# Every second block of x transposed by DMA, the split of t moved to GpSimd, and two reloads issued ahead of the stores of G

### What does this kernel compute?

```python
Bx = jnp.einsum('bni,bri->bnr', x, B[adapter_ids])        # t in the kernel
x  = x + jnp.einsum('bnr,bor->bno', Bx, A[adapter_ids])
dW = jnp.einsum('i,ijk->jk', scale * wscale, wq.astype(f32)) + jnp.dot(scale, wzp.astype(f32))
W  = weight + dW
db = jnp.einsum('i,ij->j', scale * bscale, bq.astype(f32)) + jnp.dot(scale, wzp.astype(f32))
out = x + jnp.einsum('bsi,oi->bso', x, W) + bias + db
```

### What was edited?

In the main stage blocks 2, 4, ..., 22 (11 of 24) are no longer transposed on TensorE. ScalarE writes the scaled block's high part as float16, VectorE the low part, and ScalarE issues two transposing DMAs (each 128x2048 float16, from SBUF to SBUF) and, behind them, the load of the next block; TensorE waits for their landing before the block's t. The split of t in the main stage goes from VectorE to a copy by ScalarE and six steps of GpSimd, which stand ahead of GpSimd's work on the tiles of the block. SyncE issues the loads of batch 0's first two blocks ahead of the stores of G's second half.

```diff
-        BY_DMA = ()
+        BY_DMA = tuple(range(2, MAIN, 2))
...
-                return [(late, 0.1, "x_abs"), (late, 6.5, "x_pow2"), (late, 7, "x_scaled")]
+                return [(late, 0.3, "x_abs"), (late, 6.5, "x_pow2"), (late, 7, "x_scaled")]
...
-            return [(late, 0.1, "x_abs"), (late, 6.5, "x_pow2"), (late, 7, "x_high"), (late, 11, "x_low")]
+            return [(late, 0.3, "x_abs"), (late, 6.5, "x_pow2"), (late, 7, "x_high"), (late, 11, "x_low"), (late + 1, 2, "x_send")]
...
+            for slot in range(2):
+                sp.wait_ge(kept[slot], 32 * KEPT_EACH)
+            def load_back(j):
+                sp.wait_ge(tile_done, P4_N0 + (j - 1) * COLS + 1)
+                sp.dma_start(xt[:, j % 2].rearrange("p s k c -> p (s k c)"), xt_dram[j]).then_inc(back_in[j % 2], 16)
+                sp.dma_start(t_t[:, j % 2, :], tt_dram[j]).then_inc(back_in[j % 2], 16)
+            for j in range(2):
+                load_back(j)
             for c in range(HALF // TILE):
                 store_g(sp, STEPS + c, slice(HALF + c * TILE, HALF + (c + 1) * TILE),
                         half_parts(c), g_out[c])
             for c in range(HALF // TILE):
                 sp.wait_ge(g_out[c], 16 * G_STORES)
-            for slot in range(2):
-                sp.wait_ge(kept[slot], 32 * KEPT_EACH)
-            for j in range(PER_BATCH):
...
+            for j in range(2, PER_BATCH):
+                load_back(j)
...
+                t_parts(FIRST + j, j % PER_BATCH)
                 for c in range(COLS):
                     store_tile(out_v[FIRST + j, :, c * TILE:(c + 1) * TILE], MAIN_N0 + 2 * j + c, c, slice(c * TILE, (c + 1) * TILE))
...
+            def x_send(j):
+                act.wait_ge(x_lo_ok, sum(n <= j for n in BY_DMA))
+                act.wait_ge(tile_done, MAIN_N0 + 2 * (j - 2) + 3)
+                act.wait_ge(kept[j % 2], 32 * (1 + j // 2))
+                for part, own in enumerate((x_high, x_low[:])):
+                    act.dma_start_transpose(out=xt[:, j % 2, part], in_=own).then_inc(xt_in[j % 2], 16)
+                if j + 1 < MAIN:
+                    load_x(FIRST + j + 1)
...
                         if kind == "t_parts":
-                            t_parts(FIRST + i, i % PER_BATCH)
                             dve.tensor_copy(x_inv[:, FIRST + i:FIRST + i + 1], x_sc[:, i % PER_BATCH, 1:2])
```

More of the change, by code:

```diff
@@ L293, in x_steps @@
             if j not in BY_DMA:
-                return [(late, 0.1, "x_abs"), (late, 6.5, "x_pow2"), (late, 7, "x_scaled")]
+                return [(late, 0.3, "x_abs"), (late, 6.5, "x_pow2"), (late, 7, "x_scaled")]
             if early(j):
-                return [(late - 1, 11.5, "x_abs"), (late, 0.5, "x_pow2"), (late, 1, "x_high"), (late, 5, "x_low")]
-            return [(late, 0.1, "x_abs"), (late, 6.5, "x_pow2"), (late, 7, "x_high"), (late, 11, "x_low")]
+                return [(late - 1, 11.5, "x_abs"), (late, 0.5, "x_pow2"), (late, 1, "x_high"), (late, 5, "x_low"), (late, 11, "x_send")]
+            return [(late, 0.3, "x_abs"), (late, 6.5, "x_pow2"), (late, 7, "x_high"), (late, 11, "x_low"), (late + 1, 2, "x_send")]
         main_steps = [[] for _ in range(SLOTS)]
@@ L435, in _ @@
                         load_weight(i[0] + 1, v_nat[:], main_group[kind, i] + 1)
[L436 to L443, removed]
             sp.wait_ge(wq_used, 2 * ROWS * PIECES)
@@ L451, in _ @@
                 sp.wait_ge(g_out[c], 16 * G_STORES)
-            for slot in range(2):
-                sp.wait_ge(kept[slot], 32 * KEPT_EACH)
-            for j in range(PER_BATCH):
-                sp.wait_ge(tile_done, P4_N0 + (j - 1) * COLS + 1)
-                sp.dma_start(xt[:, j % 2].rearrange("p s k c -> p (s k c)"), xt_dram[j]).then_inc(back_in[j % 2], 16)
-                sp.dma_start(t_t[:, j % 2, :], tt_dram[j]).then_inc(back_in[j % 2], 16)
+            for j in range(2, PER_BATCH):
+                load_back(j)
             def part(blk, first):
@@ L533, in store_tile, with t_parts @@
                 pool.dma_start(dst, own).then_inc(out_free[parity], 16)
-            def t_parts(q):
+            def t_parts(q, x_scale_slot):
                 thrice = t_f[:].rearrange("p (u r) -> p u r", u=1).to_broadcast([P, 3, RANK])
@@ L542, in t_parts @@
                 pool.wait_ge(x_scale, q + 1)
-                pool.tensor_copy(t_st[:, 6 * RANK:STACK], x_sc[:, q, 0:1].to_broadcast([P, 3]))
+                pool.tensor_copy(t_st[:, 6 * RANK:STACK], x_sc[:, x_scale_slot, 0:1].to_broadcast([P, 3]))
                 pool.wait_ge(t_steps, T_POOL * q + 1)
@@ L570, in _ @@
                 if kind == "t_parts":
-                    t_parts(i)
+                    t_parts(i, i)
                 elif kind == "v_parts":
@@ L715, in x_hi, with t_copy @@
                 hi(g, bank, dst[:, 0, m * GROUP:(m + 1) * GROUP, :])
+            def t_copy(q):
+                if q:
+                    act.wait_ge(t_steps, T_POOL * (q - 1) + 1)
+                act.wait_ge(t_done, q + 1)
+                act.activation(t_both[:], t_ps, ACT.Copy).then_inc(t_copied, 1)
             def tt_copy(q, slot):
@@ L798, in _ @@
                 elif kind == "t_copy":
[L799 to L802, removed]
+                    t_copy(i)
                 elif kind == "tt":
@@ L843, in main @@
                             x_to_high(i)
+                        elif kind == "x_send":
+                            x_send(i)
+                        elif kind == "t_parts":
+                            t_copy(FIRST + i)
                         elif kind == "tt":
@@ L1010, in v_lo @@
                 lo(g, bank, vt[half][:, 1, ks, bass.ds(o, P)], vt[half][:, 0, ks, bass.ds(o, P)])
[L1012 to L1028, removed]
             def g_parts(n, bank, whole, rest, parts):
```

### What does the profiler show before the change?

One profiled execution on the slowest core, in us unless ns is written; L12 is line 12 of the kernel. 1 busy time (PEld: TensorE's weight loads), 2 busy tenths in 40 slices (PEclk: granted clock), 3 DMA queues, 4 the chain that ended last, 5 costly groups with the idle time before them and its releaser, 6 DMA issues.

```text
span 1649.7 us, 22735 instructions
## 1 busy us (share of the span) xinstructions
PE 1492.6 (90%) x8946; PEld 845.5 (51%) x8946; DVE 966.1 (59%) x1578; ACT 529.0 (32%) x832; POOL 371.1 (22%) x539
## 2 busy tenths in 40 slices
PE   0347898899999999999999995999999999999996
PEld 0336787777555555555555552444444444444442
DVE  2797676813554646454554637758566566666650
ACT  1464422223435343434435321212222222222220
POOL 2034353542111111111112110112212121222211
PEclk9757999999999999999999997999999999999998
DMA  8887788874676768585676723122222222232210
GB/s 253 285 321 279 274 299 312 285 294 162 220 258 230 253 214 280 193 281 213 227 264 224 257 90 107 58 106 87 97 80 83 91 83 79 87 98 97 93 64 25
DMA packets 91434, 301.12 MB, mean 183 GB/s; under 512 B 19657, under 2 KB 23195, under 8 KB 80192
## 3 DMA queue, kind: packets, MB, share of 16 engines
q1 hardware_dynamic: 60272, 188.00, 34.2%
q10 hardware_dynamic: 14768, 70.13, 11.4%
q0 software_dynamic: 16288, 41.55, 7.1%
HBM read 226.05 MB, written 73.18 MB: 181 GB/s over the span
## 4 chain that ended last, share of the span: by engine, by line
PE 78%; DMA 8%; DVE 5%; ACT 3%; issue 3%; POOL 1%; DVEq 1%; POOLq 0%; SPq 0%; ACTq 0%
PE acc L1389 32%; PE tr L1454 18%; PE acc L1454 13%; PE acc L1373 5%; PE tr L1288 5%; DMA wq_sb<-in_wq 5%; ACT xf L668 2%; PE g_ps L1306 1%; DVE v_nat L980 1%; PE misc L1315 1%; DMA half<-in_lora_a 1%; PE tr L1460 1%; DVE half L980 1%; DMA g_st<-xf 1%; PE acc L1394 1%
## 5 line engine op out<-in xcount | busy, mean ns | idle before, releaser
L1389 PE MATMUL acc<-vt,xt 128*128 128x512 f16 x2304 | 524.2, 379 | 0.0
L1389 PEld LDWEIGHTS acc<-vt,xt 128*128 128x128 f16 x2304 | 222.3, 98 | 233.5
L980 DVE SCALAR_TENSOR_TENSOR v_nat<-wq_sb,coef,v_nat 128x1024 f32<-128x1024 int32 x192 | 239.7, 1282 | 14.7 <-DMA wq_sb<-in_wq 14.4
L531 POOL TENSOR_TENSOR out_sb<-out_sb,v_inv 128x512 f32<-128x512 f32 (+1 forms) x88 | 89.3, 1015 | 646.8 <-ACT out_sb L733 646.7
L960 DVE TENSOR_TENSOR xt<-tr,xt 128x512 f16<-128x512 f32 x104 | 70.9, 689 | 171.4 <-ACT xt L675 171.4
L632 POOL TENSOR_TENSOR xt<-xt,v_inv 128x512 f32<-128x512 f32 x56 | 70.7, 1262 | 396.2 <-ACT xt L903 395.6
L1454 PE MATMUL tr<-vt,wq_sb 128*128 128x512 f16 x672 | 149.6, 379 | 0.8 <-issue 0.8
L1454 PE MATMUL acc<-half,wq_sb 128*128 128x512 f16 x672 | 149.6, 379 | 0.0
L1373 PE MATMUL acc<-vt,half 128*128 128x256 f16 x1152 | 132.8, 277 | 1.3 <-ACT out_sb L733 1.3
L1373 PEld LDWEIGHTS acc<-vt,half 128*128 128x128 f16 x1152 | 113.8, 99 | 17.3 <-ACT out_sb L733 2.3
L733 ACT ACTIVATE out_sb<-acc,x_sc 128x512 f32<-128x512 f32 (+1 forms) x80 | 47.9, 599 | 206.6 <-PE acc L1394 124.0
(11 more groups left out here) (193 smaller groups left out, 1825.4 us busy)
## 6 DMA issues: line engine op xcount, KB each, us to landing
wq_sb<-in_wq SPq DMA_DIRECT2D x256, 512.0 KB, 5.9
x_nat<-in_x ACTq DMA_DIRECT2D x29, 1024.0 KB, 6.6
xt_parts<-xt ACTq DMA_DIRECT2D x26, 1024.0 KB
wq_sb<-xt_parts SPq DMA_DIRECT2D x42, 512.0 KB, 4.2
out<-out_sb POOLq DMA_DIRECT2D x56, 256.0 KB, 3.2
out<-xt POOLq DMA_DIRECT2D x56, 256.0 KB, 3.1
v_nat<-in_weight SPq DMA_DIRECT2D x12, 1024.0 KB, 6.0
v_nat<-xt_parts SPq DMA_DIRECT2D x14, 512.0 KB, 4.0
```

Of the source, the lines that this page charges most:

```text
L531: pool.tensor_tensor(own, own, v_inv[:, cols], ALU.mult).then_inc(out_ready, 1)
L980: dve.scalar_tensor_tensor(dst, wq_sb[:, n % WQ_SLOTS, :], coef[:, 0, a:a + 1], dst, ALU.mult, ALU.add).then_inc(wq_used, 1)
L1389: pe.matmul(bank[:], xt[:, slot, px, k, :], vt[half][:, pv, k, col:col + TILE], start=(k == 0 and s == 0), stop=False)
```

### What were the times without the change?

| | before |
|---|---|
| median of three runs | 1650.21 us |
| the profiled execution's own time | 1651.43 us |
| its span | 1649.7 us |
| PE busy | 1492.6 us, 90% |
| DVE busy | 966.1 us, 59% |
| ACT busy | 529.0 us, 32% |
| POOL busy | 371.1 us, 22% |
| main stage | about 395 to 987 us of the span |
| load of one block of x (1,024 KB, issued by ScalarE), issue to landing | 6.6 us median |
| one step of the split of t on GpSimd, in the first stage | 0.18 to 0.22 us median |

### What happened to the run time?

New time over old: 1.0764, so slower.

The changed kernel takes 1775.76 us (median of four runs, 1772.03 to 1782.2) against 1650.86 us before: a ratio of 1.0764, 95% interval 1.0724 to 1.0805. It is slower by 125 us. The profiled execution has a span of 1770.3 us, 120.6 us more than the 1649.7 us of before.

The account below looks back on a forecast made before the run. TensorE was taken to bound the main stage (588.6 of 592 us busy). 1650 less 18.5 for transposes and 18 for reloads gave 1613.5 us; with about 5 us given back, 1619 us, 8 times in 10 between 1606 and 1658.

Parts of the forecast that it names:

- a plain load of the same size lands in 6.6 us, and if a transposed block takes twice that, 13.2 us: Main stage: transposes wanted 9.3 us after sending would land in 13.2 us, so TensorE waits 3.9 us per block.
- 18.5 us of transposes: Main stage: four transpose groups at 0.42 us for each of 11 blocks leave TensorE, and 18.5 us of time go.
- 18 us behind the main stage: After G's second product: earlier reloads remove TensorE's 16.4 us wait and a slow first tile, together 18 us.
- 5 us back for ScalarE's issuing: Main stage: ScalarE issues transposes in slots where it handles V, the next x load queues behind; about 5 us lost.
- the bad case: Main stage: late transposed blocks make TensorE wait 43 us over 11 blocks, time about 1657 us; slower given 0.16.
- The DMA engines, 0.67 busy over the main stage before: Main stage: named as already 0.67 busy beside the unpriced transposing DMAs; no separate size was given.
- the split of t "should still end" in time on GpSimd: Main stage: GpSimd's steps of some 0.2 us end before TensorE wants t mid-slot; moving the split wins nothing itself.

### Why was the prediction wrong?

The prediction was 1619 us, faster with a chance of 0.78; measured were 1775.76 us. The main cause is one term: TensorE waits 138.3 us in the main stage, 12.6 us before each of 11 blocks, for transposing DMAs that run beside the loads of wq, the integer weight sets. Three numbers show it. With those blocks back on TensorE the kernel took 1643.83 us; with plain copies of the same bytes at the same place, which leave x untransposed, 1639.08 us; with the transposing DMAs kept and the loads of wq left out 1630.87 us, with 2.5 us of waiting.

- **The step that failed: "a plain load of the same size lands in 6.6 us, and if a transposed block takes twice that, 13.2 us".** The sum behind the forecast held nothing for this wait; it took off 18.5 us of transposes and 18 us behind the main stage and gave 5 us back for ScalarE's issuing. The wait stood in the bad case alone, at 43 us: I took the price of a DMA that no row showed from the nearest row of another kind, made twice that the bad case, and let it set the top of the range. A transposed block needs some 20.8 us from the first issue in a typical case (486.4 to 507.2 us), not 13.2, and is wanted after some 10 us. The mechanism of the bad case was right, its size was not: 12.6 us of waiting for each block instead of 3.9.
- **The DMA engines, 0.67 busy over the main stage before, were the row to build on.** I named it and did not use it. The share is bursts: in 40 equal slices of that stage (395 to 987 us, before) it stands at eight or nine tenths in 21 and falls to two or three between them. While a block is transposed the share is 1.06.

```profile
DMA  7892588826889368882688825888358883578521
```

- **What makes a transposed block late.** The low part of a block lands in 6.2 us without the loads of wq and in 19.1 us beside them; an unbroken copy of the same bytes beside them lands in 6.0 us. The transposed part's 2,080 packets of some 250 bytes stand against packets of 3.9 KB (72.39 MB in 18,686 packets of SyncE's queue in the stage). A copy cut into 256-byte pieces waits 57.4 us in all, so small packets are a part of it and the rest comes with transposing. The page's rows of ScalarE's queue show where some of that rest lies. The packets of ScalarE's queue took 11.4% of 16 engines' span before (1649.7 us) and 17.4% after (1770.3 us): by an estimate, the difference over 11 blocks, the transposed pair of one block fills all 16 engines for 10.9 us. The same estimate gives 6.2 us without the loads of wq (15.7% of 1629.2 us), 4.6 us for the copies in small pieces (14.2% of 1684.4) and 2.8 us for unbroken copies (13.4% of 1637.4). So a transposed block takes more of the DMA engines' time than a copy of the same bytes, and still more beside large loads; why, the runs do not show. Nor do they separate the engines from the issuing, which itself grew from 1.8 and 4.4 us to 2.8 and 6.4 us (medians of the high and the low part). The Trainium skill, "DMA: Bandwidth & Descriptors", section "Queues, rings and completion order", says that each DMA engine goes round the queues that have work and drains a whole packet, of several descriptors as a rule, from one before it switches. If the packets of the profile are such turns, which no run here shows, a queue of small packets gets few bytes for each turn; the copies in small pieces, which landed later (9.8 against 6.0 us), would fit that. The Trainium skill, "Advanced Engine Details and Errata", section "X-Bar Transpose (TRN2)", says that transposing DMAs are as fast as regular ones; without the loads of wq the landing comes near it (5.1 and 6.2 us, against 3.5 and 6.0 us for plain copies beside them), beside them it does not (8.0 and 19.1 us), and here the measurement decides.
- **The clock added to it.** TensorE's granted clock was 1.00 in the main stage before and 0.90 after: behind a wait of ten microseconds it ran at 0.50, 1.2 GHz, for the next 4 us. The product's matmuls took 537.8 us instead of 524.2. The waits and this make 152 us; less the 18.5 us of transposes that the prediction took off, the 140.5 us that the stage grew by are met within 7 us.
- **Right: the price of the transposes taken off TensorE, 18.5 us.** After the change a slot with transposes of x takes 12.36 us (461.83 to 474.19 us) and one without 10.58 (1115.20 to 1125.78), 1.78 us a block or 19.6 us. (The prediction counted 24 of the product's matmuls in 5.24 us; the chain of waits before has 5.18 to 5.20 us, and with 5.19 its own sum gives 19.5 us.) But the step from there to the time was wrong even apart from the DMAs: with plain copies in place of the transposing DMAs, which landed in time, the main stage took 593.0 us against 591.3 before. The shorter slots ran into waits of 10.9 us for B's parts, which had not shown before, and of 3.8 us for GpSimd's split of t.
- **Wrong by 12 us: the split of t "should still end" in time on GpSimd.** I counted its steps, most of which are as short as I said, and not what stands ahead of them in GpSimd's list: a tile, its store and four loads, 6.8 us in one such block. With no block transposed by DMA TensorE waited 10.0 us for the split, at first blocks of a batch; the kernel took 1643.83 us with it there, and 1631.43 us with it on VectorE, the reloads ahead of G's stores in both.
- **Right: the reloads ahead of G's stores, 18 us.** In the whole change 18.2 us were won behind the main stage: the wait of 16.4 us went whole and the first tile ran at full speed. Alone, on the kernel before, they bring it to 1631.43 us, ratio 0.9897 (0.9862 to 0.9933); this is the one part of the change that wins.

### What carries over to other kernels?

Price a DMA by what runs beside it while it runs: a stage's mean share of the DMA engines says little. Here a transposing DMA beside a stream of large loads took three times what it took without them (19.1 against 6.2 us), and cutting a plain copy into small pieces was enough to make it late. Work taken off the engine that bounds a stage is worth its time only until another wait ends last; look for what comes just in time today. When steps move to an engine with an in-order list, count what stands ahead of them there at the worst place, not their own length.

### What had not been expected of the hardware

- Issuing a transposing DMA holds ScalarE: 2.8 and 6.4 us (medians of the high and the low part, longest 12.7) beside the loads of wq, 1.8 and 4.4 us without them, and 0.5 and 0.6 us for plain copies of the same size.
- Writing a part in the order that the DMA needs reads x with a step of 16 elements: ScalarE's pass over 128x2048 took 3.80 us instead of 2.00 us for the plain scaling. It also writes float16 where the scaling writes float32; the two were not separated.
- Some of GpSimd's steps over 128x16 or 128x32 elements take 1.1 to 1.3 us instead of 0.22 (seen with no block transposed by DMA); which ones varies from block to block.
